# Mixed LoRA feed-forward: base weights and LoRA-B tiles moved up by 32 bytes in SBUF

**Profiler page.** How to read it: one execution, slowest core, us unless ns; L and a number is a source line. 1 busy time by engine, 2 the same in 40 slices (tenths; PEclk the granted TensorE clock), 3 DMA queues, 4 the chain that set the end, 5 groups by cost and what they waited for, 6 DMA issues and landing times.

```text
span 114.4 us, 2148 instructions
## 1 busy us (share of the span) xinstructions
PE 110.6 (97%) x688; PEld 97.6 (85%) x688; DVE 63.9 (56%) x238; ACT 38.0 (33%) x105; POOL 18.3 (16%) x72
## 2 busy tenths in 40 slices
PE   6999999999999999999999999999999999999990
PEld 6999889889897888989897888989897898989890
DVE  2166996437456572745436664563616848573651
ACT  4078672505153130605052150605133240513130
POOL 3706797002021100202020200200000000000000
PEclk9999999999999999999999999999999999999999
DMA  1999999300000302010000222002000220700204
GB/s 52 301 355 403 389 389 390 135 3 0 0 6 28 148 8 95 0 67 30 0 0 0 99 85 79 21 0 92 0 0 0 92 97 4 271 0 0 92 34 153
DMA packets 6476, 11.19 MB, mean 98 GB/s; under 512 B 674, under 2 KB 1442, under 8 KB 6466
## 3 DMA queue, kind: packets, MB, share of 16 engines
q1 hardware_dynamic: 6464, 11.07, 26.6%
q10 hardware_dynamic: 2, 0.00, 0.0%
HBM read 6.87 MB, written 4.19 MB: 97 GB/s over the span
## 4 chain that ended last, share of the span: by engine, by line
PE 97%; DVE 0%; issue 0%
PE yT_ps L457 13%; PE out_ps L494 13%; PE out_ps L496 13%; PE out_ps L507 13%; PE hl_ps L470 6%; PE hl_ps L481 6%; PE hl_ps L474 6%; PE out_ps L525 3%; PE out_ps L529 3%; PE out_ps L526 3%; PE out_ps L531 3%; PE out_ps L535 3%; PE gT_ps L518 3%; PE gT_ps L552 3%; PE out_ps L546 1%; PE out_ps L538 1%
## 5 line engine op out<-in xcount | busy, mean ns | idle before, releaser
L494 PE MATMUL out_ps<-base_w_hi,y_hi 128*128 128x512 f32 (+1 forms) x68 | 25.9, 385 | 0.0
L496 PE MATMUL out_ps<-base_w_hi,y_lo 128*128 128x512 f32 (+1 forms) x68 | 25.5, 379 | 0.0
L315 DVE TENSOR_TENSOR y_lo<-yT_ps,y_hi 128x512 fp32r<-128x512 f32 x15 | 10.3, 689 | 26.2 <-ACT y_hi L238 26.2
L238 ACT CAST y_hi<-yT_ps 128x512 fp32r<-128x512 f32 x15 | 8.8, 587 | 43.8 <-PE yT_ps L457 43.8
L204 POOL COPY blocks<-mix_w 32x32 f32 x62 | 14.7, 237 | 50.2 <-PE yT_ps L457 45.8
L457 PEld LDWEIGHTS yT_ps<-blocks,x_all 128*128 128x128 f32 x120 | 16.6, 207 | 1.5 <-issue 0.7
L507 PE MATMUL out_ps<-base_w_lo,y_hi 128*128 128x512 f32 (+1 forms) x68 | 17.4, 380 | 0.0
L457 PE MATMUL yT_ps<-blocks,x_all 128*128 128x128 f32 x120 | 17.3, 293 | 0.0
L496 PEld LDWEIGHTS out_ps<-base_w_hi,y_lo 128*128 128x128 f32 x68 | 12.8, 188 | 2.0
L494 PEld LDWEIGHTS out_ps<-base_w_hi,y_hi 128*128 128x128 f32 x68 | 12.8, 188 | 2.0
L507 PEld LDWEIGHTS out_ps<-base_w_lo,y_hi 128*128 128x128 f32 x68 | 12.3, 188 | 2.4
(11 more groups left out here) (69 smaller groups left out, 140.4 us busy)
## 6 DMA issues: line engine op xcount, KB each, us to landing
x_all<-x SPq DMA_DIRECT2D x16, 256.0 KB, 8.1
out<-result SPq DMA_DIRECT2D x15, 256.0 KB, 2.0
base_w<-base_wT SPq DMA_DIRECT2D x4, 256.0 KB, 5.3
lb<-lora_b SPq DMA_DIRECT2D x2, 512.0 KB, 6.9
hl_w<-hl_wT SPq DMA_DIRECT2D x2, 252.0 KB, 4.2
out<-result SPq DMA_DIRECT2D x2, 128.0 KB, 1.7
mix_w<-mix_weights SPq DMA_DIRECT2D x1, 64.0 KB, 1.8
cond<-condition ACTq DMA_DIRECT2D x1, 0.2 KB
```

The costliest lines, as they stand in the source:

```text
L238: nc.scalar.copy(y_hi[g % Y_BUFS][:], yT_of[g]).then_inc(y_hi_ready, 1)
L315: nc.vector.tensor_tensor(y_lo[g % Y_BUFS][:], yT_of[g], y_hi[g % Y_BUFS][:].bitcast(F32), ALU.subtract).then_inc(y_lo_ready, 1)
L494: nc.tensor.matmul(out_ps[bank][:, cols], y_hi[i][:, k, :], base_w_hi[:, k, cols], start=(k == 0), stop=False)
L496: nc.tensor.matmul(out_ps[bank][:, cols], y_lo[i][:, k, :], base_w_hi[:, k, cols], start=False, stop=False)
```

**Timings so far.**

- median of three runs: 115.84 us (115.63 to 116.13)
- the profiled execution's own time: 116.18 us
- its span: 114.4 us
- TensorE matmul (PE) busy: 110.6 us, 97%
- TensorE weight load (PEld) busy: 97.6 us, 85%
- VectorE / ScalarE / GpSimd busy: 63.9 / 38.0 / 18.3 us
- 128x512 base matmuls, mean of one: 392 to 398 ns

**Computes.**

```python
W = weights[condition]                                   # 64 x 32 x 32
xf = einsum('bct,bcd->bdt', x, W).reshape(2048, 512)
base = xf @ base_W.T                                     # 512 x 512
top_vals, top_idx = top_k(xf @ gate_W.T, 2)              # 28 experts
gate_full = zeros((2048, 28)).at[rows, top_idx].add(softmax(top_vals))
h = einsum('nd,erd->ner', xf, lora_A)                    # rank 8
h = h * (gate_full * 2.0)[:, :, None]
lora_out = einsum('ner,eor->no', h, lora_B)
out = x + (base + lora_out).reshape(x.shape)
```

**Patch.** Two unused tiles are declared. The first, 8 float32 (32 bytes) in every partition, lies ahead of the rounded base weights, so `base_w_hi`, `base_w_lo`, `lb`, `lb_mix` and `lb_lo` all start 32 bytes higher. The second, 96 bytes, lies behind them, so that every tile after it starts 128 bytes higher than before and keeps its address mod 128. Instructions, waits, transfers and their order are the same.

```diff
+HALF_LINE = 8
...
         base_w = sb("base_w", [P, TC, D_OUT])
+        sb("moved_up", [P, HALF_LINE])
         base_w_hi = sb("base_w_hi", [P, TC, D_OUT], F32R)
         base_w_lo = sb("base_w_lo", [P, TC, D_OUT], F32R)
         lb = sb("lb", [P, 4, D_OUT])
         lb_mix = sb("lb_mix", [P, 4, D_OUT], F32R)
         lb_lo = sb("lb_lo", [P, D_OUT], F32R)
+        sb("moved_back", [P, 3 * HALF_LINE])
 
         gated = sb("gated", [P, 2 * P])
```

**Estimate beforehand.** The prediction took TensorE to bound the kernel everywhere, with no work added, removed or reordered. It summed 115.84 + 0 to 0.3 us for straddled lines to about 115.9 us, between 114.3 and 117.4, with 0.48 on the same time.

**After the run.** Change in run time: +0.64%.

The changed kernel took 117.10 us (median of 6 runs, 116.29 to 117.27) against 116.01 us for the kernel before beside it (6 runs, 115.63 to 116.41). The ratio is 1.0064, with a 95% interval of 1.0035 to 1.0092: slower, by 0.4 to 1.1 us, which is clear of the noise and under 1%. (The ratio is estimated from the single runs and is not the quotient of the medians.)

A forecast was written before the change was run, and what follows sets the result against it.

The forecast's parts named there:

- TensorE bounds the kernel, and nothing but its streamed reads is touched on the path: TensorE holds 97% of the chain of waits at full clock; only streamed tiles' addresses move, their splits off the end's path.
- A 2 ns change in each of 288 wide matmuls, 0.6 us, would be the edge of what counts: Wide matmuls on moved tiles, 0.23 us apart, fill 66 of 114.4 us; 2 ns more each would be 0.6 us.
- The two LoRA-A weight tiles differ by 64 bytes in their start mod 128 and take 279 and 280 ns: Matmuls on hl_w_hi and hl_w_lo: near-equal times taken to show indifference to a 64-byte shift, not to 32.
- Half of a 64-byte line more costs at most a column or two: Straddled line at each end of moved tiles' reads: 306 matmuls x 0.9 ns, 0.3 us at most.
- The rival for a slower end: Extra half line costs 16 columns' time, 7 ns, in each of 306 matmuls: 2.1 us, 118.0 us; slower given 0.25.
- The rival for a faster end: Wide matmuls' 5 ns above 225 may come from weight load meeting stream; shift frees up to 1.5 us, 114.3; faster 0.27.

**Why the prediction's number held and its reasons did not.**

The main cause of the measured 0.64% is this: the streamed weight tiles were moved against the stationary tiles with which they are used (the `y` and `gT` tiles, which TensorE loads as weights), and each full-width matmul then follows the one before it after 233.3 ns instead of 230.1. 258 such matmuls on a TensorE that is never idle in the steady rounds give 258 x 3.2 ns = 0.8 us, and the changed trace is 0.9 us longer from the first base matmul on; the ratio's interval is 0.4 to 1.1 us. The start address itself is not what counts: with all tiles up by 32 bytes the weights stand at the very addresses of the changed kernel and the spacing is 230.0 ns, ratio 0.9991.

All kernels side by side. "Spacing" is the mean distance between the starts of full-width matmuls. With it stands the change in the distance between streamed and stationary tile against the kernel before:

| moved | base weights - y, bytes | LoRA-B - gT, bytes | base spacing, ns | LoRA-B spacing, ns | ratio |
|---|---|---|---|---|---|
| kernel before | 0 | 0 | 229.9 | 230.5 | 1 |
| nothing (unused bytes behind) | 0 | 0 | 229.9 | 230.4 | 0.9999 |
| all tiles, 32 up | 0 | 0 | 229.9 | 230.4 | 0.9991 |
| later tiles, 128 up | 0 | -128 | 230.5 | 232.0 | 1.0008 |
| y tiles alone, 32 up | -32 | 0 | 232.1 | 228.1 | 1.0003 |
| the change | +32 | -96 | 233.1 | 233.8 | 1.0064 |
| base weights alone, 32 up | +32 | 0 | 233.5 | 230.1 | 1.0073 |
| the change with 64 bytes | +64 | -64 | 232.9 | 233.1 | 1.0059 |
| stationary tiles alone | +96 | -32 | 233.8 | 233.5 | 1.0068 |
| stationary tiles and the change | +128 | -128 | 233.1 | 233.1 | 1.0070 |
| base weights and all behind, 128 up | +128 | 0 | 232.7 | 230.9 | 1.0084 |

In each column of spacings, every row with the old distance lies at 230.9 ns or below, every row with another at 232.0 or above. No start phase sorts the rows: the 64-byte shift and the 128-byte shift start the weights on a multiple of 64 and are slow, the shift of everything starts them 32 bytes off and is fast. The spacing doesn't account for every ratio in full: with base weights and all behind them 128 bytes up it gives 0.5 us, and the ratio 0.6 to 1.3 us.

Point by point:

- **TensorE bounds the kernel, and nothing but its streamed reads is touched on the path.** Right. TensorE held 97% of the chain before and 96% after, and 258 full-width matmuls times the growth of the spacing, 0.8 us, lies inside the measured 0.4 to 1.1 us.
- **A 2 ns change in each of 288 wide matmuls, 0.6 us, would be the edge of what counts.** Right in scale: 3.2 ns gave 0.8 us. The count was a little high, as it took in the 12 matmuls on 32 rows, which start four at a time within 10 ns.
- **The two LoRA-A weight tiles differ by 64 bytes in their start mod 128 and take 279 and 280 ns, so a shift of 64 bytes is indifferent.** Wrong step. With the streamed tiles 64 bytes up, base matmuls took 232.9 ns from start to start, against 229.9 before. The comparison could not show it: the rows of those tiles are 1,008 bytes long, so each of their means already mixes four starts mod 64, and the two tiles lie at different distances from `y` anyway.
- **Half of a 64-byte line more costs at most a column or two, 0.9 ns, so 115.84 + 0 to 0.3 us.** This is the term that failed, both in size and in kind. The growth was 3.2 ns, 0.8 us. It came from the distance between the tiles, and no run shows a line of 64 bytes. 117.10 us lay inside the range of 114.3 to 117.4 because the range left room for rivals whose mechanisms did not come; that the number held is luck.
- **The rival for a slower end: half a line more costs a whole line's time, 7 ns in each of 306 matmuls, 2.1 us.** Right in direction, but more than twice too large, and its mechanism fell: with the tiles 64 bytes up, where they again start on a multiple of 64, the cost stayed.
- **The rival for a faster end: weight load and stream meet at some address phase, and the shift frees up to 1.5 us.** The right place to look, the placement of two operands to each other, with the wrong sign: the kernel before had the good placement and the change left it.

The Trainium skill, page "TensorE: Matmul & The Clock Gate", section "Step-by-step: what each phase is for", says that TensorE's SBUF side has two independent read ports, one for the streamed operand and one for the weight load. By a plain reading of that, the distance between the two tiles would not matter; here changing it moved the spacing by 3 ns, and the measurement decides. The same page's section "Back-to-back issue gap" puts an isolated warm matmul at N / 2.4 + 2.5 ns, by which 512 columns would be 215.8 ns, an estimate. For a steady stream in which each matmul has its weight load, as here, the section gives about 131 ns; such pairs came 230 ns apart in the kernel before, and the measurement decides.

The page "SBUF — State Buffer" of the Trainium skill, section "SBUF: two separate sides", says that TensorE never waits on the other engines at SBUF. The traces agree in so far as the growth isn't confined to moments when another engine writes `y`. With base weights 128 bytes up, spacings of 236 ns recur through all 12 base matmuls of a group, while ScalarE's write of `y_hi` takes 0.59 us of some 6.4. No run left those writes out.

What stays open is the mechanism inside. The runs show that the distance matters, that moving `y` alone is enough to change the base matmuls, and that matmuls whose tiles haven't moved can change as well. The 252-column matmuls, which load `y` tiles too, didn't slow when their distance to them changed by -32 or +96 bytes (116.2 ns apart against 116.5); why not is open. That the weight load's read and the stream's read delay each other is the obvious reading, but no run took the weight load away, so it is argued and not shown. Which distances are good can't be read off these few placements either.

**What to carry to other kernels.**

An unused tile, a resized buffer or a new order of declarations can slow a kernel bound by TensorE with not one instruction changed, through the distance between the tiles it streams and the tiles it loads as weights; here the slowed kernels took 0.6 to 0.8% more. Before a difference of that size is put down to an edit, compare start-to-start distances of matmuls that the edit didn't touch, and set a kernel beside it that has the edit's addresses without the edit. Aligning starts to 64 bytes was no protection: with the weights 64 or 128 bytes up, on a multiple of 64, the kernel was as slow as with them 32 bytes up.

**What the runs showed of the hardware that was not expected.**

- The start-to-start distance of identical wide matmuls is no constant but a repeating pattern, and it goes with the addresses. In the kernel before, 512-column matmuls came 226, 229 and 232 ns apart by turns (mean 230); in the changed one 231, 232 and 237 (mean 233). The two other builds with the same distances between tiles gave the same sequence within a nanosecond or two through the steady groups.
- 32 bytes are enough to change it: +32 bytes between `y` and base weights cost 3.2 to 3.6 ns in each full-width base matmul, -32 bytes cost 2.2 ns.
- Tiles that stay put are not safe from it: with only `y` moved, LoRA-B matmuls, on tiles that stayed where they were, came 228.1 ns apart instead of 230.5.
- Profiled spans of single executions hid the effect, 114.4 against 114.5 us, since the first 16 mix records took 3.32 us in one and 2.13 us in the other.
